# Four graph layers in one call: the first sums gathered ahead of the destinations' rows, and another load and store order in the last edge stage

### Which function is being tuned?

```python
edge_index = jnp.stack([src, dst])
x = _layernorm(x + _L0_gnn_ref(x, edge_index, L0_gnn_W1, ...), axis=-1)
x = _layernorm(x + _L1_gnn_ref(x, edge_attr_64, src, dst, ...), axis=-1)
x = _layernorm(x + _L2_gnn_ref(x, edge_index, L2_gnn_W, ...), axis=-1)
x = _layernorm(x + _L3_gnn_ref(x, edge_index, edge_weight1, L3_gnn_W1, ...), axis=-1)

def gcn_conv(x, W, b, src, dst, n):          # of the first layer, used twice in it
    h = x @ W
    ...
    norm = dinv[s] * dinv[d]
    msg = h[s] * norm[:, None]
    out = jax.ops.segment_sum(msg, d, num_segments=n)
    return out + b
```

### Which lines change?

The stage `h0` is moved behind `e1` on SyncE, TensorE, ScalarE and VectorE, and in the order of the semaphores' counts. GpSimd gathers `ov0` ahead of `xd`. `run` gets a lead in chunks for each load and a distance in chunks for the store; all stages keep lead 3 and distance 2 except `e8`, where the store goes to distance 4, and the load `lx` comes ahead of `lf` with lead 2.

```diff
         P_node0 = Phase(sems, NODE_CHUNKS, {"hid": 1, "relu0": 1, "relu1": 1, **LN}, {"ld": 1, "st": 1})
-        P_h0 = Phase(sems, BLOCKS, {"tr": 1, "evd": 1, "hid": 1, "relu0": 1, "relu1": 1, **LN}, {"ld": 1, "st": 2})
         P_e1 = Phase(sems, BLOCKS, {"tr": 1, "vec": 3, ...
+        P_h0 = Phase(sems, BLOCKS, {"tr": 1, "evd": 1, "hid": 1, "relu0": 1, "relu1": 1, **LN}, {"ld": 1, "st": 2})
...
-        GATHERS = ["xs", "xd", "ov0", "ov1", "ov2", "ov3", "ov4"]
+        GATHERS = ["xs", "ov0", "xd", "ov1", "ov2", "ov3", "ov4"]
...
-            def run(P, loads, store):
+            def run(P, loads, store, back=2):
 
                 groups = P.chunks // 4
 
-                def load_all(i, u):
-                    for name, load in loads:
-                        for dst, src in load(i, u):
-                            sp.dma_start(dst, src).then_inc(P.s(f"{name}{u}"), 16)
+                def load_all(k, i=None):
+                    for name, load, lead in loads:
+                        by, u = divmod(k + lead, 4)
+                        if i is not None or k + lead < P.chunks:
+                            for dst, src in load(by if i is None else i + by if by else i, u):
+                                sp.dma_start(dst, src).then_inc(P.s(f"{name}{u}"), 16)
...
                 def known(k):
-                    if k >= 2:
-                        stores(*divmod(k - 2, 4))
-                    if k + 3 < P.chunks:
-                        load_all(*divmod(k + 3, 4))
+                    if k >= back:
+                        stores(*divmod(k - back, 4))
+                    load_all(k)
 
                 for k in (0, 1, 2):
-                    load_all(0, k)
+                    for name, load, lead in loads:
+                        if k < lead:
+                            for dst, src in load(0, k):
+                                sp.dma_start(dst, src).then_inc(P.s(f"{name}{k}"), 16)
                 for k in range(8):
                     known(k)
                 with sp.Fori(2, groups - 1) as i:
                     for u in range(4):
-                        stores(*((i, u - 2) if u >= 2 else (i - 1, u + 2)))
-                        load_all(*((i, 3) if u == 0 else (i + 1, u - 1)))
-                for k in range(4 * (groups - 1), P.chunks + 2):
+                        stores(*((i, u - back) if u >= back else (i - 1, u - back + 4)))
+                        load_all(u, i)
+                for k in range(4 * (groups - 1), P.chunks + back):
                     known(k)
...
-            run(P_e8, (("ld", load), ("lf", late), ("lx", last)), store)
+            run(P_e8, (("ld", load, 3), ("lx", last, 2), ("lf", late, 3)), store, 4)
...
             gather_pass("xs", lambda k, m: idx_src[:, bass.ds(k * TILES, m * TILES)], x, D, NODES - 1, XSR)
             all_stored("xs")
-            gather_pass("xd", lambda k, m: idx_dst[:, bass.ds(k * TILES, m * TILES)], x, D, NODES - 1, XDR)
-            all_stored("xd")
             po.wait_ge(s_info, 1)
             for t, (P, back) in enumerate(((P_e0, False), (P_e1, True), (P_e3, False), (P_e5, False), (P_e7, False))):
                 P.all_done(po)
...
                 all_stored(f"ov{t}")
+                if t == 0:
+                    gather_pass("xd", lambda k, m: idx_dst[:, bass.ds(k * TILES, m * TILES)], x, D, NODES - 1, XDR)
+                    all_stored("xd")
...
```

More of the change, by code:

```diff
@@ L586, in store @@
                 yield table(0, n), flat(u)
-            run(P_e0, (("ld", load),), store)
+            run(P_e0, (("ld", load, 3),), store)
             P_e0.all_done(sp)
@@ L598, in _ @@
             P_node0.all_done(sp)
[L600 to L612, removed]
             def load(i, u):
@@ L634, in store, with load @@
                 yield table(1, n), flat(u)
-            run(P_e1, (("ld", load), ("lf", late)), store)
+            run(P_e1, (("ld", load, 3), ("lf", late, 3)), store)
             P_e1.all_done(sp)
+            def load(i, u):
+                P_h0.free(sp, "tr", i, u)
+                gathered(sp, "xd", i, u)
+                yield rows(0, u), XDR[P_h0.at(i, u), :, :]
+            def store(i, u):
+                n = P_h0.at(i, u)
+                P_h0.wait(sp, "evd", n)
+                yield XD[n, :, :], P_h0.B["in0"][:, u, :]
+                P_h0.wait(sp, "out", n)
+                yield X1H[n, :, :], P_h0.B["o0"][:, u, :]
+            run(P_h0, (("ld", load, 3),), store)
+            P_h0.all_done(sp)
             def load(i, u):
@@ L653, in store @@
                 yield X1D[n, :, :], P_d1.B["o0"][:, u, :]
-            run(P_d1, (("ld", load), ("lf", late)), store)
+            run(P_d1, (("ld", load, 3), ("lf", late, 3)), store)
             P_d1.all_done(sp)
@@ L685, in store @@
                 yield TC[k, :, :], P_e2.B["o2"][:, u, :]
-            run(P_e2, (("ld", load), ("lf", late)), store)
+            run(P_e2, (("ld", load, 3), ("lf", late, 3)), store)
             P_e2.all_done(sp)
@@ L700, in store @@
                 yield table(2, n), flat(u)
-            run(P_e3, (("ld", load),), store)
+            run(P_e3, (("ld", load, 3),), store)
             P_e3.all_done(sp)
@@ L745, in store @@
                 yield table(3, n), flat(u)
-            run(P_e5, (("ld", load), ("lf", late)), store)
+            run(P_e5, (("ld", load, 3), ("lf", late, 3)), store)
             P_e5.all_done(sp)
@@ L786, in store @@
                 yield X3S[P_e6s.at(i, u), :, :], P_e6s.B["o0"][:, u, :]
-            run(P_e6s, (("ld", load),), store)
+            run(P_e6s, (("ld", load, 3),), store)
             P_e6s.all_done(sp)
@@ L808, in store @@
                 yield table(4, n), flat(u)
-            run(P_e7, (("ld", load), ("lf", late)), store)
+            run(P_e7, (("ld", load, 3), ("lf", late, 3)), store)
             P_e7.all_done(sp)
@@ L1164, in tr, with hid, g, rows @@
             def tr(i, u):
+                P_e1.landed(pe, "ld", i, u)
+                P_e1.free(pe, "msg", i, u)
+                to_features(at_bank(P_e1, u, 0), rows_in[0][:, u]).then_inc(P_e1.s("tr"), 1)
+            def hid(i, u):
+                P_e1.wait(pe, "vec", P_e1.at(i, u))
+                P_e1.free(pe, "evrow", i, u)
+                hidden(P_e1, u, "in0").then_inc(P_e1.s("hid"), 1)
+            def g(i, u):
+                P_e1.wait(pe, "relu0", P_e1.at(i, u))
+                P_e1.wait(pe, "relu1", P_e1.at(i, u))
+                back(P_e1, u, 0, "w2a", "w2b", "c", "d").then_inc(P_e1.s("g"), 1)
+            def rows(i, u):
+                rows_of(P_e1, i, u, 1, "e", "scan")
+            in_turn(pe, P_e1, [(1, hid), (3, rows), (0, tr), (1, g)])
+            P_e1.all_done(pe)
+            def tr(i, u):
                 P_h0.landed(pe, "ld", i, u)
@@ L1183, in _ @@
             P_h0.all_done(pe)
[L1185 to L1204, removed]
             def hid(i, u):
@@ L1505, in _, with relu, evrow @@
             node0(P_node0)
+            def relu(i, u):
+                P_e1.free(ac, "g", i, u)
+                P_e1.wait(ac, "hid", P_e1.at(i, u))
+                act(P_e1.B["c"][:, u, :], at_bank(P_e1, u, 0), ACT.Relu, bias=K["b1"]).then_inc(P_e1.s("relu0"), 1)
+                act(P_e1.B["d"][:, u, :], at_bank(P_e1, u, 1), ACT.Relu, bias=K["b1"]).then_inc(P_e1.s("relu1"), 1)
+            def evrow(i, u):
+                rows_evac(P_e1, i, u, 1)
+            in_turn(ac, P_e1, [(1, relu), (3, evrow)])
+            P_e1.all_done(ac)
             def ev(i, u):
@@ L1525, in _ @@
             P_h0.all_done(ac)
[L1527 to L1537, removed]
             def relu(i, u):
@@ L2076, in _ @@
             node0(P_node0)
[L2078 to L2087, removed]
             def source(i, u):
@@ L2108, in _, with relu, last @@
             clear_carry(2)
+            def relu(i, u):
+                P_h0.free(dv, "y", i, u)
+                P_h0.wait(dv, "hid", P_h0.at(i, u))
+                relu_hidden(P_h0, i, u, 1, "b")
+            def last(i, u):
+                normed(P_h0, i, u, 0, K["cb2"])
+            in_turn(dv, P_h0, [(1, relu), (3, last)])
+            P_h0.all_done(dv)
             def sums(i, u):
```

### What did one profiled run look like?

How to read it: one execution, slowest core, us unless ns; L and a number is a source line. 1 busy time by engine, 2 the same in 40 slices (tenths; PEclk the granted TensorE clock), 3 DMA queues, 4 the chain that set the end, 5 groups by cost and what they waited for, 6 DMA issues and landing times.

```text
span 3994.3 us, 50556 instructions
## 1 busy us (share of the span) xinstructions
PE 2681.7 (67%) x8442; PEld 1116.2 (28%) x8442; DVE 2334.8 (58%) x3992; ACT 2135.6 (53%) x3463; POOL 2297.2 (58%) x1910
## 2 busy tenths in 40 slices
PE   2965899896366974146888667467679984444694
PEld 1423222222121432112333332123234431211242
DVE  3986343327377866864555875534977774333474
ACT  0312677652144435967888666355258882222584
POOL 6787777778768880058870017872038882554046
PEclk9975999998588987567999778779889996665797
DMA  5339666558487965555554652766954436554332
GB/s 136 94 89 312 190 187 188 152 170 246 135 238 220 291 191 168 172 160 158 171 180 137 223 193 67 210 199 200 290 177 123 119 112 170 129 127 127 89 114 79
DMA packets 418918, 672.66 MB, mean 168 GB/s; under 512 B 111401, under 2 KB 336410, under 8 KB 418688
## 3 DMA queue, kind: packets, MB, share of 16 engines
q1 hardware_dynamic: 327360, 591.46, 48.3%
q0 software_dynamic: 91456, 80.17, 9.0%
HBM read 404.51 MB, written 296.98 MB: 176 GB/s over the span
## 4 chain that ended last, share of the span: by engine, by line
PE 23%; issue 22%; POOL 20%; DVE 12%; ACT 11%; DMA 8%; SPq 2%; DVEq 1%; POOLq 1%; ACTq 1%
POOL gat L938 17%; PE banks L1055 16%; DMA bufs<-rows 5%; ACT bufs L1433 3%; DVE bufs L2057 3%; PE banks L1076 2%; PE banks L1051 2%; DVE bufs L2042 2%; SPq L523 1%; ACT bufs L1435 1%; ACT bufs L1427 1%; DVE bufs L2045 1%; ACT bufs L1629 1%; PE banks L1045 1%; DVE bufs L2287 1%
## 5 line engine op out<-in xcount | busy, mean ns | idle before, releaser
L938 POOL DMA_INDIRECT gat<-tab,gidx x1000 | 1351.7, 1352 | 350.2 <-issue 306.1
L2057 DVE TENSOR_TENSOR bufs<-bufs 128x500 f32<-128x500 f32 x775 | 520.5, 679 | 468.1 <-DMA bufs<-rows 334.6
L1055 PE MATMUL banks<-bufs,mats 128*128 128x500 f32 (+1 forms) x1450 | 636.9, 677 | 178.4 <-DVE bufs L2393 53.8
L938 POOL DMA_INDIRECT gat<-in_x,gidx x400 | 523.3, 1308 | 140.7 <-issue 129.2
L1055 PE MATMUL banks<-bufs,J 128*128 128x500 f32 x1050 | 528.5, 630 | 53.2 <-ACT bufs L1427 51.8
L1433 ACT ACTIVATE bufs<-banks,cols 128x500 f32<-128x500 f32 x525 | 351.2, 669 | 306.7 <-PE banks L1055 306.6
L1055 PE MATMUL banks<-bufs,C 128*128 128x500 f32 x550 | 332.6, 732 | 247.0 <-DVE bufs L2057 152.7
L929 POOL COPY gidx<-src_info 125x16 int32 (+2 forms) x65 | 17.0, 262 | 758.0 <-DMA tab<-rows_out 753.7
L1015 POOL DMA_INDIRECT out<-gat,gidx x200 | 249.6, 1248 | 242.5 <-issue 229.8
L1038 PE MATMUL banks<-ident,rows_in 125*128 125x125 f32 x800 | 158.4, 340 | 331.6 <-DMA bufs<-hs 142.6
L1055 PEld LDWEIGHTS banks<-bufs,mats 128*128 128x128 f32 (+1 forms) x1450 | 198.0, 205 | 549.4 <-issue 237.7
(11 more groups left out here) (239 smaller groups left out, 4158.5 us busy)
## 6 DMA issues: line engine op xcount, KB each, us to landing
x<-bufs SPq DMA_DIRECT2D x200, 250.0 KB
bufs<-x SPq DMA_DIRECT2D x200, 250.0 KB
tab<-rows_out SPq DMA_DIRECT2D x125, 256.0 KB
rows_in<-ov SPq DMA_DIRECT2D x125, 256.0 KB
ov<-gat POOLq DMA_DIRECT2D x60, 512.0 KB
bufs<-rows SPq DMA_DIRECT2D x200, 125.0 KB, 5.2
bufs<-in_xt SPq DMA_DIRECT2D x100, 250.0 KB
out<-rows_out SPq DMA_DIRECT2D x100, 224.0 KB
```

The costliest lines, as they stand in the source:

```text
L938: po.indirect_dma_start(dst[0:TILE, u, at, :], None, source, bass.IndirectOffsetOnAxis(ap=gidx[:, u, t:t + 1], axis=0), bounds_check=bound ...
L1055: return mm(dst, w, v, start=True, stop=True)
L2057: return v.tensor_tensor(out, a, b, op)
```

### How fast was the old version?

| | before |
|---|---|
| time, median of 3 runs | 3999.12 us (3992.02 to 4005.01) |
| the profiled execution's own time | 3995.91 us |
| span of the profile | 3994.3 us |
| PE busy | 2681.7 us (67%) |
| DVE busy | 2334.8 us (58%) |
| POOL busy | 2297.2 us (58%) |
| ACT busy | 2135.6 us (53%) |
| mean granted TensorE clock | 0.831 of full speed |
| moved by DMA | 672.66 MB, mean 168 GB/s |

### Did it help?

Faster: a run takes 5.3% less time than it did.

The kernel after the change takes 3783.05 us (median of 4 runs, 3776.02 to 3791.62); the kernel before, timed beside it, 3996.21 us. The ratio is 0.9465, with a 95% interval from 0.9438 to 0.9491: 213 us less. The profiled execution, the slowest of the four, has a span of 3790.0 us against 3994.3 us, 204 us less; no engine's busy total moved by more than about 2%.

The account below looks back on a forecast made before the run. The prediction took GpSimd to limit the gathers and the store's wait, holding back loads, to limit the last edge stage; 3999 - 8 (gathers) - 165 (last edge stage) = 3826 us, range 3770 to 3895.

Parts of the forecast that it names:

- the late operand one chunk less ahead: Last edge stage: with the store four back, brings loads about two turns earlier; VectorE's 13.5 us wait should leave the loop.
- the saving in the last edge stage: Last edge stage: a turn of 11 us instead of 18.6 mean, about 22 turns gain, 165 us in all.
- a floor of 9.5 us: Last edge stage: the DMA engines' bound on a turn if never idle, 0.51 x 466 / 25 = 9.5 us.
- the number of turns that gain: Last edge stage: about 22 turns were to get shorter.
- The way to the other side: Transfers collide in the last stage, which gains nothing; the destinations' delay pushes the next stage back 20 us: 4019 us; slower 0.02.
- The order of the gathers: GpSimd's gathers: one tail is swapped for a shorter one, worth some 8 us.
- The forecast start of the second gather of sums: GpSimd's gathers: 408 + 363 + 344 = 1115 us, against 1123 us before.
- the pause of 32 us: GpSimd, ahead of the second gather of sums: its one pause, said to be the first source stage's tail.

### Why was the prediction right, and which term was too small?

The prediction was 3826 us, in a range from 3770 to 3895, and the kernel took 3783 us. Direction, place and mechanism were right; the saving was forecast at 173 us and measured at 213.

The main cause is the store of the last edge stage. SyncE issues that stage's loads and stores in one queue, and the store of a block had to wait, at the head of the queue, for rows that are the stage's last product, two blocks back; the loads three blocks ahead stood behind it. They were issued half a turn ahead of their use (a turn is the time from one block to the next), and VectorE waited 12.5 us of every 19.7 us turn for the factors, the rows that its first product of a block takes (212.0 us over 17 turns). With the store four blocks back the loads go out about two turns ahead of their use, and 2.1 us of wait are left in a turn of 9.6 us (31.7 us over 15 turns). The lines are from the table of waits between 3380 and 3720 us before the change and between 3380 and 3527 us after it (total us, times, longest), VectorE's wait for factors and SyncE's for the rows that it stores; first before, then after:

```profile
DVE bufs L2057 <- DMA bufs<-rows: 212.0, 17, 13.8
SPq L42 <- ACT rows_out L1450: 186.6, 12, 16.5
SPq L527 <- ACT rows_out L1450: 76.8, 5, 16.1
```

```profile
DVE bufs L2062 <- DMA bufs<-rows: 31.7, 15, 3.2
SPq L42 <- ACT rows_out L1455: 58.3, 12, 7.9
SPq L529 <- ACT rows_out L1455: 22.3, 4, 8.4
```

The store has not stopped waiting: SyncE waited 263 us for rows in 17 turns before, 15.5 us each, and still waits 81 us in 16 turns, 5.0 us each. What changed is how many blocks pass in one round of the chain of waits, from a product through rows, store and load to the product that the load feeds. Before, a round took 20.9 us and was one turn (products at 3469.5 and 3490.4 us). After, a round takes 28.9 us, but it spans three turns (products at 3383.4 and 3412.2, with two others between them).

That the store is the cause is shown by runs: of two kernels that both have the new order of the gathers and the old order of the loads, the one with the store two blocks back took 3992.7 us and the one with the store four back 3786.5 us, 206 us less. The new order and lead of the loads with the store left in its place gave 4002.6 us (one run), no gain at all. With the whole new last edge stage and the old order of the gathers the kernel took 3789.0 us. The prediction had named both, the store and "the late operand one chunk less ahead", as what brings the loads forward; the second carries nothing that can be measured.

The term that was too small is the saving in the last edge stage, because the turn after the change was put too long. The prediction put it at 11 us, above a floor of 9.5 us that it worked out from the DMA engines' busy share of the stage before (0.51 x 466 us / 25 blocks); it gave no reason for the 1.5 us between. The transfers run without a pause: the share is 1.04 in the steady part, and the turn is 9.6 us, at that floor. The old turn was put too short: 18.6 us was the stage's mean with its start and end, and the steady turns took 19.7. Both errors made the saving too small; the number of turns that gain, 22, was slightly too large (209.5 us saved at 10.1 us a turn are 20.7 turns). Over the 24 intervals between the stores the saving is 409.6 - 200.1 = 209.5 us, where 165 were forecast. That the transfers are the bound now is shown by taking two of the three factor rows out of the loads: the kernel fell by another 46 us, to 3739.7 us, the DMA share to 0.76, and the wait for factors vanished from the table of waits. The Trainium skill, in "Perfetto Trace Analysis", section "Identifying the Most-Contended Engine", advises against judging DMA by the busy share of its 16 engines and for taking the use of HBM bandwidth, and then finding which DMA resource binds. Here the measurement decides the other way: the share gave the new turn, and 246 GB/s gave no sign of a bound, since in this same kernel's profile one fortieth of the span runs at 293.

The way to the other side that the prediction named, transfers that collide in the last stage, is there, but costs far less than the store's wait did. In the chain of waits, factors took 7.6 to 9.3 us from issue to the product that needed them before the change (3440 to 3540 us), and take 15.7 to 19.4 us after it (3360 to 3480 us); two lines before, then three after:

```profile
3461.70 7.64 DMA bufs<-rows
...
3502.28 9.25 DMA bufs<-rows
```

```profile
3367.57 15.67 DMA bufs<-rows
...
3395.28 16.83 DMA bufs<-rows
...
3422.72 19.42 DMA bufs<-rows
```

That is up to two turns of 9.6 us, which is about what the loads now have; the rest is the 2 us that VectorE waits.

The order of the gathers was forecast to bring 8 us and brings some 6 (3992.7 against 3999.1 us with that order alone). The forecast start of the second gather of sums came out, at 1114 us where 1115 was forecast and 1123 stood before, in part because two errors cancel: the first gather of sums started at 408 us as forecast and took 349 us instead of 363, the destinations' took 352 instead of 344. The default path ended 28 us behind the gather of its rows (20 forecast), the destinations' stage 23 us later than before, and the next stage, whose rows the second gather brings, still ended 6 us sooner. One thing was said wrongly: the pause of 32 us that went away was the tail of the second source stage, not of the first; the first one's tail, 24 us, is what came in its place. What became of those 6 us further on is open. In all five profiles with the new order that next stage's last store comes at 1543 to 1548 us, in the two without it at 1551 and 1553; at the last store of sums to a table, near 2946 us, the two groups overlap (2943 to 2949 against 2944 and 2952), so single profiles can't follow a gain of this size to the end.

### What carries over to other kernels?

In a queue that both waits and issues, a store that waits for the newest result holds back every load behind it; put it back by more blocks, here from two to the four slots that each buffer has, so that the loads behind it go out earlier, here two turns ahead of their use, even if the store still waits. Other distances were not run. The new floor can be estimated before the change is made: the DMA engines' share of a steady stretch times the length of a turn (0.50 x 19.7 = 9.9 us) was close to what a turn cost once the loads were no longer held (9.6 us), and the busiest engine's time for a block, 7.0 us of VectorE here, is the other floor. A reordering that only swaps one pipeline tail for another is worth the difference of the tails, not the tail: here 32 us against 24.

### What did the runs show of the hardware?

Prefetched deep enough, the transfers of this stage ran at a DMA share of 1.04 over 147 us, with loads, stores and GpSimd's scatters of single rows together, and the DMA work of a turn hardly grew by the overlap: 0.50 x 19.7 = 9.9 us before, 1.04 x 9.6 = 10.0 us after. With faster turns PE's own work was shorter too, 145 us in place of 206 for the same 400 instructions, as the granted clock of the stage rose from 0.62 to 0.82; with two factor rows left out, and PE busy 67% of a stretch, it was 0.97.
